# C row copied ahead of the exponentials, weights rounded on GpSimd, shift row in PSUM, norms on GpSimd

### Which function is being tuned?

```python
def act_quant(x):
    scale = 127.0 / jnp.clip(jnp.max(jnp.abs(x), axis=-1, keepdims=True), 1e-05)
    q = jnp.clip(jnp.round(x * scale), -128.0, 127.0) / scale
    return x + jax.lax.stop_gradient(q - x)
def weight_quant(w):
    scale = 1.0 / jnp.clip(jnp.mean(jnp.abs(w)), 1e-05)
    q = jnp.clip(jnp.round(w * scale), -1.0, 1.0) / scale
    return w + jax.lax.stop_gradient(q - w)
def bitlinear158(x, w, b):
    return jnp.einsum('bsd,od->bso', act_quant(rms_norm(x)), weight_quant(w)) + b
def _L0_ffn_ref(x, w1, b1, ln_g, ln_b, w2, b2):          # w1 1024x256, w2 256x1024
    h = jax.nn.gelu(jax.nn.silu(bitlinear158(x, w1, b1)), approximate=False)
    return bitlinear158(layer_norm(h, ln_g, ln_b), w2, b2)

def step(h, inp):                                       # state space, 16 states, 128 steps
    delta_t, B_t, C_t, x_t = inp
    dA = jnp.exp(delta_t[..., None] * A)
    h = h * dA + (delta_t * x_t)[..., None] * B_t[:, None, :]
    return (h, jnp.einsum('bdn,bn->bd', h, C_t))

x = x + _L0_attn_ref(_layernorm(x), ...)                # 16 heads of 128, weights in 4-bit codes
x = x + _L0_xattn_ref(..., _layernorm(x), ctx_2048)
x = x + _L0_ffn_ref(_layernorm(x), ...)
x = x + _L1_attn_ref(_layernorm(x), ...)                # the state-space part
x = x + _L1_xattn_ref(ctx_2048, ctx_2048, _layernorm(x), ...)
x = x + _L1_ffn_ref(_layernorm(x), ...)                 # 16 experts
```

### Which lines change?

Four edits. In the state-space loop the copy of the C row is issued ahead of the next unit's exponentials. Three of the norms (those with fewer than two `ahead` parts: ahead of the recurrence, the state-space part and the experts) write their normed tiles on GpSimd, as a scale and an offset that VectorE prepares; in all norms ScalarE evacuates two groups behind. Both feed-forward weights are made ternary on GpSimd in the first block, with the clamp taken ahead of the rounding constant's removal. The shift row is copied into a PSUM bank, from which VectorE adds it, and in the second quantisation ScalarE does the first pass of every odd tile.

```diff
@@ -118,7 +118,8 @@
...
-    sd = s.sb("sd", [P, NB])
+    sd, offset = s.sb("sd", [P, NB]), s.sb("offset", [P, NB])
+    by_pool = norm and len(ahead) < 2
...
@@ -139,6 +140,15 @@
         def _(pool):
             for first in ahead[1:2]:
                 first(pool)
+            if by_pool:
+                for h in range(NG):
+                    pool.wait_ge(inverted, 2 * (h + 1))
+                    wait(pool, n_turned, h - 1)
+                    for b in range(GB):
+                        t = GB * h + b
+                        last = nc.gpsimd.tensor_scalar(xn[:, h % 2, b, :], X[:, t, :], sd[:, t:t + 1],
+                                                       offset[:, t:t + 1], ALU.mult, ALU.add)
+                    last.then_inc(normed, 1)
 
         @block.tensor
         def _(pe):
@@ -194,13 +204,18 @@
                     h = g - 1
                     dve.wait_ge(rooted, h + 1)
                     nc.vector.reciprocal(sd[:, GB * h:GB * g], sd[:, GB * h:GB * g]).then_inc(inverted, 1)
-                    dve.wait_ge(inverted, h + 1)
-                    wait(dve, n_turned, h - 1)
-                    for b in range(GB):
-                        t = GB * h + b
-                        last = nc.vector.tensor_scalar(xn[:, h % 2, b, :], X[:, t, :], mv[:, t, 0:1],
-                                                       sd[:, t:t + 1], ALU.subtract, ALU.mult)
-                    last.then_inc(normed, 1)
+                    if by_pool:
+                        dve.wait_ge(inverted, 2 * h + 1)
+                        nc.vector.scalar_tensor_tensor(offset[:, GB * h:GB * g], mv[:, GB * h:GB * g, 0], -1.0,
+                                                       sd[:, GB * h:GB * g], ALU.mult, ALU.mult).then_inc(inverted, 1)
+                    else:
+                        dve.wait_ge(inverted, h + 1)
+                        wait(dve, n_turned, h - 1)
+                        for b in range(GB):
+                            t = GB * h + b
+                            last = nc.vector.tensor_scalar(xn[:, h % 2, b, :], X[:, t, :], mv[:, t, 0:1],
+                                                           sd[:, t:t + 1], ALU.subtract, ALU.mult)
+                        last.then_inc(normed, 1)
                 if XL is not None and g >= 2:
                     h = g - 2
                     dve.wait_ge(head_kept, h + 1)
@@ -211,26 +226,26 @@
         @block.scalar
         def _(act):
             if norm:
-                for g in range(NG + 1):
-                    for first in ahead[2:3]:
-                        first(g)
+                for g in range(NG + 2):
+                    if g <= NG:
+                        for first in ahead[2:3]:
+                            first(g)
                     if g < NG:
                         act.wait_ge(aggregated, GB * (g + 1))
                         nc.scalar.activation(sd[:, GB * g:GB * g + GB], mv[:, GB * g:GB * g + GB, 1], ACT.Sqrt,
                                              bias=eps[:, :]).then_inc(rooted, 1)
-                    if g:
-                        h = g - 1
-                        act.wait_ge(n_turned, g)
+                    if g >= 2:
+                        h = g - 2
+                        act.wait_ge(n_turned, h + 1)
                         to = XT if XH is None else XH
                         nc.scalar.activation(to[:, :, GB * h:GB * h + GB, :],
                                              fore[h % 2][:, :, :, :].rearrange("p b c t -> p c b t"),
                                              ACT.Copy).then_inc(head_kept, 1)
-                    if g and context is not None:
-                        h = g - 1
-                        act.wait_ge(c_turned, g)
-                        nc.scalar.activation(context[2][:, :, GB * h:GB * h + GB, :],
-                                             back[h % 2][:, :, :].rearrange("p b (c t) -> p c b t", c=CH),
-                                             ACT.Copy).then_inc(c_kept, 1)
+                        if context is not None:
+                            act.wait_ge(c_turned, h + 1)
+                            nc.scalar.activation(context[2][:, :, GB * h:GB * h + GB, :],
+                                                 back[h % 2][:, :, :].rearrange("p b (c t) -> p c b t", c=CH),
+                                                 ACT.Copy).then_inc(c_kept, 1)
 
 
 def stage_attention(nc, codes_q, scales_q, bq, codes_k, scales_k, bk, codes_v, scales_v, bv, codes_o, scales_o, bo,
@@ -763,7 +778,8 @@
     steps = s.sb("steps", [P, 2, D])
     q = s.sb("q", [P, 2, D], BF16)
     qT = s.sb("q_turned", [P, 2, CH, T], BF16)
-    wide, square = s.sb("wide", [P, H]), s.sb("square", [P, H])
+    wide, square = s.sb("wide", [P, 2, H]), s.sb("square", [P, H])
+    half_way = s.sb("half_way", [P, 1])
     shift = s.sb("shift_by_mean", [P, NB])
     q2 = s.sb("q2", [P, 2, H], BF16)
     q2T = s.sb("q2_turned", [P, 2, HC, T], BF16)
@@ -777,6 +793,7 @@
 
     distance = HB[:, NB // 2:NB // 2 + NB * D // H, :].rearrange("p k (b d) -> p (k b) d", d=D)
     negated, apart, farthest_made = (s.sem(n) for n in ("negated", "apart", "farthest_made"))
+    shift_kept, act_widened, fac2_made = s.sem("shift_kept"), s.sem("act_widened"), s.sem("fac2_made")
     y_turned, y_added, w2_ternary, w2_turned, w2_kept, scaled, shift_made, centred, gained = (s.sem(n) for n in (
         "y_turned", "y_added", "w2_ternary", "w2_turned", "w2_kept", "scaled", "shift_made", "centred", "gained"))
 
@@ -811,6 +828,19 @@
                 act.wait_ge(turned, 2 + c)
                 nc.scalar.activation(W1T[:, c, :], w_bank[c][:, :], ACT.Copy).then_inc(kept, 1)
 
+        @block.gpsimd
+        def _(pool):
+            pool.wait_ge(scaled, 1)
+            for k, (W, Q, done) in enumerate(((W1, Q1, ternary), (W2, Q2, w2_ternary))):
+                nc.gpsimd.tensor_scalar(W[:, :, :], W[:, :, :], scale[:, k:k + 1], ROUND, ALU.mult,
+                                        ALU.add).then_inc(done, 1)
+                pool.wait_ge(done, 1)
+                nc.gpsimd.tensor_scalar(W[:, :, :], W[:, :, :], ROUND + 1.0, ROUND - 1.0, ALU.min,
+                                        ALU.max).then_inc(done, 1)
+                pool.wait_ge(done, 2)
+                nc.gpsimd.tensor_scalar(Q[:, :, :], W[:, :, :], -ROUND, 1.0, ALU.add,
+                                        ALU.mult).then_inc(done, 1)
+
         @block.tensor
         def _(pe):
             def turn_back(g):
@@ -827,7 +857,7 @@
             nc.tensor.matmul(sum_bank[:, :], ones[:, :], size[:, :], start=True, stop=True).then_inc(turned, 1)
             turn_back(2)
             turn_back(3)
-            pe.wait_ge(ternary, 1)
+            pe.wait_ge(ternary, 3)
             for c in range(CH):
                 for o in range(HC):
                     last = nc.tensor.transpose(w_bank[c][:, o * P:(o + 1) * P], Q1[:, o, c * P:(c + 1) * P],
@@ -864,10 +894,6 @@
             dve.wait_ge(turned, 1)
             step(nc.vector.tensor_scalar(unit[:, :], sum_bank[:, :], 1.0 / COUNT, 1e-5, ALU.mult, ALU.max))
             nc.vector.reciprocal(scale[:, :], unit[:, :]).then_inc(scaled, 1)
-            dve.wait_ge(scaled, 1)
-            step(nc.vector.tensor_scalar(W1[:, :, :], W1[:, :, :], scale[:, 0:1], ROUND, ALU.mult, ALU.add))
-            step(nc.vector.tensor_scalar(W1[:, :, :], W1[:, :, :], ROUND, 1.0, ALU.subtract, ALU.min))
-            nc.vector.tensor_scalar(Q1[:, :, :], W1[:, :, :], -1.0, None, ALU.max).then_inc(ternary, 1)
             update(2)
             farthest(1)
             update(3)
...
@@ -954,10 +980,11 @@
 
             def normalise(n, r):
                 dve.wait_ge(gained, n + 1)
-                nc.vector.tensor_tensor(HB[:, n, :], HB[:, n, :], B[:, :], ALU.add).then_inc(h_normed, 1)
+                nc.vector.tensor_tensor(HB[:, n, :], HB[:, n, :], z_bank[0][:, :], ALU.add).then_inc(h_normed, 1)
                 dve.wait_ge(h_normed, n + 1)
                 nc.vector.tensor_reduce(size2[:, bass.ds(n, 1)], HB[:, n, :], AX.X, ALU.max,
                                         apply_absolute_value=True).then_inc(measured, 1)
+            dve.wait_ge(shift_kept, 1)
             tiles(dve, normalise)
             dve.wait_ge(measured, 1 + NB)
             dve.wait_ge(rooted, 4)
@@ -965,17 +992,22 @@
             step(nc.vector.tensor_tensor(size2[:, :], size2[:, :], hrstd[:, :], ALU.mult))
             step(nc.vector.tensor_scalar(dq2[:, :], size2[:, :], 1e-5, 1.0 / LEVELS, ALU.max, ALU.mult))
             step(nc.vector.reciprocal(fac2[:, :], dq2[:, :]))
-            step(nc.vector.tensor_tensor(fac2[:, :], fac2[:, :], hrstd[:, :], ALU.mult))
+            nc.vector.tensor_tensor(fac2[:, :], fac2[:, :], hrstd[:, :], ALU.mult).then_inc(fac2_made, 1)
+            nc.vector.memset(half_way[:, :], ROUND).then_inc(fac2_made, 1)
+            dve.wait_ge(fac2_made, 2)
             step(nc.vector.tensor_scalar(dq2[:, :], dq2[:, :], unit[:, 1:2], None, ALU.mult))
```

(41 more changed lines are left out.)

### What did one profiled run look like?

How to read it: one execution, slowest core, us unless ns; L and a number is a source line. 1 busy time by engine, 2 the same in 40 slices (tenths; PEclk the granted TensorE clock), 3 DMA queues, 4 the chain that set the end, 5 groups by cost and what they waited for, 6 DMA issues and landing times. The chain is left out here.

```text
span 1775.0 us, 21324 instructions
## 1 busy us (share of the span) xinstructions
PE 1366.7 (77%) x6772; PEld 1047.9 (59%) x6772; DVE 1038.9 (59%) x1519; ACT 712.3 (40%) x1559; POOL 751.6 (42%) x643
## 2 busy tenths in 40 slices
PE   3899999999997114006778878676159999999997
PEld 3798898988986011004323223266138888888886
DVE  5344444444444878798488888779953333333333
ACT  3344444444442434763566556333033333323321
POOL 2322323323210513480188777569534444444332
PEclk8999999999998557558889899979569999999999
DMA  6421022020000020000000000100110101010001
GB/s 182 79 49 37 13 49 48 0 47 0 0 0 0 0 86 0 0 0 13 0 0 1 1 1 0 49 1 1 49 44 5 49 1 48 1 48 0 0 0 47
DMA packets 38214, 42.15 MB, mean 24 GB/s; under 512 B 4880, under 2 KB 34496, under 8 KB 38016
## 3 DMA queue, kind: packets, MB, share of 16 engines
q1 hardware_dynamic: 38144, 41.30, 8.8%
HBM read 39.19 MB, written 2.10 MB: 23 GB/s over the span
## 5 line engine op out<-in xcount | busy, mean ns | idle before, releaser
L1909 POOL TENSOR_TENSOR moe_hidden_rest<-moe_hidden,moe_hidden_head 128x512 fp32r<-128x512 f32 x100 | 129.0, 1290 | 266.3 <-ACT moe_hidden_head L1880 266.3
L1948 DVE TENSOR_TENSOR moe_scaled<-moe_silu,moe_value_bank 128x512 f32<-128x512 f32 x100 | 68.8, 688 | 261.0 <-PE moe_value_bank L1835 261.0
L360 POOL TENSOR_TENSOR attn_probs<-attn_probs,attn_inverse_sums 128x512 f32<-128x512 f32 x64 | 66.6, 1041 | 351.8 <-DVE attn_inverse_sums L514 351.8
L1887 ACT ACTIVATE moe_silu<-moe_gate_bank 128x512 f32<-128x512 f32 x100 | 59.8, 598 | 297.6 <-PE moe_gate_bank L1835 297.6
L1422 POOL TENSOR_TENSOR s_u<-s_dx,s_b_rows 128x1024 f32<-128x1024 f32 x64 | 152.1, 2395 | 4.8 <-ACT s_b_rows L1380 4.8
L1464 DVE TENSOR_TENSOR_SCAN s_h<-s_decay,s_u 128x1024 f32<-128x1024 f32 x64 | 146.1, 2282 | 5.9 <-POOL s_u L1422 5.5
L1335 PE MATMUL s_y_bank<-s_hc,all_ident 128*128 128x512 f32 x256 | 135.1, 652 | 2.0 <-ACT s_y L1370 1.5
L558 ACT ACTIVATE attn_probs<-attn_s_bank,attn_neg_max 128x128 f32<-128x128 f32 x256 | 90.5, 365 | 66.9 <-DVE attn_neg_max L507 66.9
L531 ACT ACTIVATE attn_probs_turned<-attn_t_bank 128x512 f32<-128x512 f32 x64 | 38.2, 597 | 167.4 <-PE attn_t_bank L398 167.4
L500 DVE TENSOR_SCALAR attn_keys<-attn_k_bank,attn_bk 128x512 f32<-128x512 f32 x64 | 48.1, 751 | 72.7 <-PE attn_k_bank L379 72.7
L1391 ACT ACTIVATE s_decay<-s_delta,s_a 128x508 f32<-128x508 f32 x128 | 82.4, 681 | 8.6 <-DVE s_h L1464 8.6
(11 more groups left out here) (307 smaller groups left out, 4091.5 us busy)
## 6 DMA issues: line engine op xcount, KB each, us to landing
moe_raw<-in_moe_gate SPq DMA_DIRECT2D x5, 640.0 KB, 4.1
moe_raw<-in_moe_value SPq DMA_DIRECT2D x5, 640.0 KB, 5.3
moe_raw<-in_moe_down SPq DMA_DIRECT2D x5, 640.0 KB, 7.4
all_x<-in_x SPq DMA_DIRECT2D x4, 512.0 KB, 5.5
all_y<-in_ctx SPq DMA_DIRECT2D x1, 2048.0 KB, 12.4
attn_codes<-in_L_attn_wq_codes SPq DMA_DIRECT2D x8, 256.0 KB, 2.5
attn_scales<-in_L_attn_wq_scales SPq DMA_DIRECT2D x32, 64.0 KB, 3.3
attn_codes<-in_L_attn_wk_codes SPq DMA_DIRECT2D x8, 256.0 KB, 3.9
```

Source lines behind the costliest of these rows:

```text
L360: nc.gpsimd.tensor_tensor(PR[:, j, :, :], PR[:, j, :, :], RS[:, j, :].unsqueeze(2).to_broadcast([P, GB, T]), ALU.mult).then_inc(probs_made, 1)
L1909: nc.gpsimd.tensor_tensor(HL[:, r, :], hidden[:, r, :], HH[:, r, :].bitcast(F32), ALU.subtract).then_inc(hl_made, 1)
L1948: nc.vector.tensor_tensor(scaled[:, r, :], silu[:, r, :], value_bank[r][:, :], ALU.mult).then_inc(scaled_made, 1)
```

### How long did it take before?

| | |
|---|---|
| time, median of 3 runs | 1774.63 us (1774.24 to 1791.47) |
| the profiled execution's own time | 1776.74 us |
| its span | 1775.0 us |
| TensorE (PE) | 1366.7 us busy, 77% |
| VectorE (DVE) | 1038.9 us, 59% |
| ScalarE (ACT) | 712.3 us, 40% |
| GpSimd (POOL) | 751.6 us, 42% |

### Did it help?

The kernel now needs 1.7% less time.

The changed kernel took 1746.48 us (median of 4 runs, 1745.47 to 1749.64) against 1775.74 us for the kernel before (4 runs): a ratio of 0.9834, 95% interval 0.981 to 0.9859, 29 us less. Its profiled execution took 1749.64 us, its span 1747.8 us against 1775.0 us. The mean granted TensorE clock was 0.89 of full speed in both profiled executions, so the clock does not explain the difference.

A forecast was written before the change was run, and what follows sets the result against it. VectorE was taken as the bound in scan, second quantisation and norms, GpSimd in the feed-forward's second norm. Terms of 8, 10, 5, 0 and 10 us sum to 33, taken as 29: 1746 us, range 1730 to 1764.

The forecast's parts named there:

- Rounding on GpSimd: Feed-forward's first block: rounding both weights there ends the block some 10 us later, small VectorE operations give about 10 back: 0.
- The other half of the step: Feed-forward, behind the rounding: small VectorE operations, one of which took 4.52 us, run freely and give about 10 us back.
- Shift row in PSUM: Feed-forward's second norm: GpSimd and VectorE lose their contention, VectorE binds at about 2.6 us a tile: 16 times 0.6, 10 us.
- Second quantisation: Feed-forward's second quantisation: every other 0.75 us pass leaves VectorE, the bound: 8 times 0.75 is 6 us, 5 counted.
- Norms on GpSimd: Three norms: VectorE, the bound, loses 4 times 0.474 us a group: about 3.5 us a norm, 10 in all.
- C row: State-space scan: with the copy ahead of the exponentials, each of 12 VectorE waits gives back 0.6 to 0.7 us: 8 us.
- Evacuation two groups behind: Norms: ScalarE's evacuation two groups behind costs nothing visible.

The follow-up runs named there:

- these two parts alone: Kernel before with only both feed-forward weights rounded on GpSimd in the first block with new arithmetic and the shift row added from PSUM: 1753.61 us, ratio 0.9879.

### Why was the prediction right in the sum and wrong in its terms?

1746 us were predicted and 1746.5 measured. That is luck: errors of opposite sign cancelled, as one term of nothing was worth 12 us and one of 10 us was worth nothing, and the terms' sum of 33 us had been lowered to 29 without a step that says why.

- **Main cause.** The feed-forward is 25.3 of the 27.2 us between the two spans: 13.3 us in its second norm and 12.0 us ahead of its first quantised tile. With these two parts alone the kernel took 1753.6 us against 1774.8 for the kernel before beside it, with 45.5 and 33.9 us in the two stages, as in the full change (45.6 and 34.0; before 58.9 and 46.0).
- **Rounding on GpSimd, forecast 0, measured 12 us.** The step that failed: "its passes with minimum are slow (7.09 us), so the block ends some 10 us later". The 7.09 us belonged to subtract with minimum. The new passes, minimum with maximum and add with multiply, take 1.9 us each, and from the recurrence's last output to the second block's start it took 29.6 us, with both weights rounded in it, against 31.3. The other half of the step held: VectorE's small operations, which took 13.1 us beside the slow passes, take 2.7 us. With the old arithmetic in the new place the passes were 7.09 and 5.37 us again, the stage took 50.0 us, 4.0 more than before the change, and the kernel 1764.5 us; with the new arithmetic and the second weight in its old place the stage took 35.1 us and the kernel 1749.1. The arithmetic is what pays, and without it the new place would have cost.
- **Shift row in PSUM, forecast 10 us, measured 13.3.** That contention between the two engines would go was right. Who set the pace was misread: it was said to be GpSimd, with 3.21 us a tile. In the kernel before (timeline):

```profile
783.34 9.92 POOL L1005 TENSOR_TENSOR ffn_hidden<-ffn_hidden,ffn_gain 128x1024 f32<-128x1024 f32 x3
...
785.73 2.03 DVE L957 TENSOR_TENSOR ffn_hidden<-ffn_hidden,ffn_shift 128x1024 f32 x1
...
787.90 1.22 DVE L959 TENSOR_REDUCE ffn_size<-ffn_hidden  x1
...
789.03 2.01 DVE L957 TENSOR_TENSOR ffn_hidden<-ffn_hidden,ffn_shift 128x1024 f32 x1
...
795.61 1.21 DVE L957 TENSOR_TENSOR ffn_hidden<-ffn_hidden,ffn_shift 128x1024 f32 x1
```

  VectorE's addition with two SBUF operands took some 2.02 us beside GpSimd's multiplication and 1.21 for the last tile, when GpSimd had finished. A tile cost VectorE 3.30 us (785.73 to 789.03), and it waited for GpSimd only once, 3.7 us ahead of the first tile. GpSimd ran at the same 3.30 us a tile, and ended 5 us ahead of VectorE. With the row in PSUM the addition takes 1.21 throughout, GpSimd 2.37 instead of 3.21, and VectorE 2.48 us a tile. So the term is 16 times (3.30 - 2.48), 13 us, where 3.21 less 2.6 had been counted.
- **Second quantisation, forecast 5 us, measured 0.8.** VectorE was the bound before, but a pass taken from it is not time taken from the stage. Two tiles took 3.9 us before and after: the pass that left VectorE came into a ring. In the changed kernel (timeline):

```profile
785.56 1.23 ACT L1143 ACTIVATE ffn_wide<-ffn_hidden,ffn_half_way,ffn_fac 128x1024 f32<-128x1024 f32 x1
...
786.89 0.69 DVE L1010 TENSOR_SCALAR ffn_q<-ffn_wide 128x1024 bf16<-128x1024 f32 x1
...
787.84 0.61 PE L1055 MATMUL ffn_turn_bank<-all_identb,ffn_q 128*128 128x128 bf16 x8
...
788.54 1.02 ACT L1138 ACTIVATE ffn_q_turned<-ffn_turn_bank 128x1024 bf16<-128x1024 bf16 x1 [0.30 <-PE ffn_turn_bank L1055]
...
789.47 1.23 ACT L1143 ACTIVATE ffn_wide<-ffn_hidden,ffn_half_way,ffn_fac 128x1024 f32<-128x1024 f32 x1
```

  ScalarE widens (1.23), VectorE rounds (0.69), TensorE turns (0.61), ScalarE evacuates (1.02) and only then widens the next odd tile: with the hand-offs 3.9 us, as long as VectorE's work on two tiles had been.
- **Norms on GpSimd, forecast 10 us, measured none.** Removed work was counted as removed time, and priced by a mean over all norms, 4 times 0.474 us, where a group of the norm ahead of the recurrence took 1.38. GpSimd takes 2.16 us for it, and as TensorE turns that group before it turns back the next of the last part's output, the delay comes back to VectorE. The three norms took 61.9 us before and 63.0 after. With VectorE writing all norms again they took 61.9 us and the kernel 1743.8, ratio 0.9826 against 0.9834.
- **C row, forecast 8 us, measured 3.9.** The step that failed is that the later exponentials would cost nothing more. VectorE's waits for the copied row fell by 9.5 us, from 21.8 in 12 places to 12.3 in 9, but its wait for the exponentials ahead of a scan grew from 0.3 to 3.3, and one for the C row in PSUM by 1.4. With the copy put back the scan took 248.4 us against 244.7.
- **Evacuation two groups behind, forecast nothing.** This held: with it and with VectorE writing the normed tiles, the three norms took 21.2, 17.4 and 23.3 us, as in the kernel before.

### What carries over to other kernels?

A GpSimd pass must be priced by its own pair of operations: here a clamp of 2048 columns cost 1.9 or 7.1 us by how it was written. Before work is moved off an engine, follow the ring that the moved piece joins: which instruction stands behind it in the program of its new engine, and which engine waits for its result. Here VectorE lost 0.75 us of work on every second tile and 1.4 us a norm group without the kernel getting shorter. And look at which engine waits, not at the longest mean: in the second norm VectorE waited once in 16 tiles, and the stage ended with it.

### What did the runs show of the hardware that was not expected?

GpSimd's tensor-scalar on 128x2048 fp32, two constants or one constant and a column: multiply with add 1.97 us, add with multiply 1.90, minimum with maximum 1.89; subtract with minimum, add with minimum, minimum with subtract, maximum with multiply and maximum with minimum 7.07 to 7.10; maximum alone 5.37. The fast passes, 1.89 to 1.97 us, lie 7 to 12% above it; the slow pairs take four times the estimate and a maximum alone three times, and there the measurement decides.

A VectorE operation beside such a pass can be held until it ends: one on 4 columns took 6.27 us beside the slow pass, and others on 16 columns took 0.17 us beside one.
